# Ends of stages reordered in a two-block perceiver kernel: half products amid drains, value products two tiles ahead

**Profile.** How to read it: one execution, slowest core, us unless ns; L and a number is a source line. 1 busy time by engine, 2 the same in 40 slices (tenths; PEclk the granted TensorE clock), 3 DMA queues, 4 the chain that set the end, 5 groups by cost and what they waited for, 6 DMA issues and landing times.

```text
span 1772.6 us, 37833 instructions
## 1 busy us (share of the span) xinstructions
PE 1635.6 (92%) x16830; PEld 1312.3 (74%) x16830; DVE 940.7 (53%) x1377; ACT 644.9 (36%) x1136; POOL 191.2 (11%) x168
## 2 busy tenths in 40 slices
PE   6888789999889899998999999999979988889996
PEld 3634677888667688876888888888867777777885
DVE  5312774335337574462555555555545156468996
ACT  2211063334424411112333333333342511338982
POOL 1300520000000000030000000000003000074331
PEclk9999799999889899999999999999989989899998
DMA  5397001111010111102111111111120200069995
GB/s 213 133 358 291 1 25 54 48 48 54 24 49 4 49 48 48 48 25 79 38 55 55 56 55 55 55 50 31 33 78 3 74 4 4 25 239 382 411 403 192
DMA packets 60673, 172.57 MB, mean 97 GB/s; under 512 B 7280, under 2 KB 24192, under 8 KB 50016
## 3 DMA queue, kind: packets, MB, share of 16 engines
q1 hardware_dynamic: 53536, 153.86, 24.1%
q0 software_dynamic: 3664, 10.27, 1.5%
q10 hardware_dynamic: 3312, 6.03, 0.9%
HBM read 151.68 MB, written 18.39 MB: 96 GB/s over the span
## 4 chain that ended last, share of the span: by engine, by line
PE 78%; DVE 9%; issue 5%; ACT 3%; POOL 2%; DMA 1%; SPq 1%; ACTq 0%; DVEq 0%; POOLq 0%
PE PS L808 22%; PE PS L810 20%; PE PS L809 20%; PE PS L1208 2%; PE PS L1063 2%; PE PS L1177 2%; PE PS L960 1%; PE PS L1210 1%; PE PS L939 1%; DVE Wl L1820 1%; DVE bns L1755 1%; PE PS L1192 1%; PE PS L1077 1%; PE PS L1305 1%; POOL xs_dram L1722 1%
## 5 line engine op out<-in xcount | busy, mean ns | idle before, releaser
L808 PE MATMUL PS<-T1h,Wh 128*128 128x512 f32 x480 | 194.5, 405 | 18.7 <-DVE T1l L1833 11.7
L1686 POOL TENSOR_TENSOR rs<-ve,half 128x1 f32<-128x1 f32 (+1 forms) x64 | 46.7, 730 | 1380.6 <-DVE ve L1770 1054.5
L809 PE MATMUL PS<-T1l,Wh 128*128 128x512 f32 x480 | 192.2, 401 | 0.0
L810 PE MATMUL PS<-T1h,Wl 128*128 128x512 f32 x480 | 192.0, 400 | 0.0
L1820 DVE TENSOR_TENSOR Wl<-W,Wh 128x2048 fp32r<-128x2048 f32 x45 | 103.0, 2291 | 113.6 <-ACT Wh L1354 113.6
L808 PE MATMUL PS<-CTh,Wh 128*128 128x256 f32 x512 | 148.1, 289 | 0.6 <-ACT SCP L1559 0.6
L810 PE MATMUL PS<-CTh,Wl 128*128 128x256 f32 x512 | 144.8, 283 | 0.0
L809 PE MATMUL PS<-CTl,Wh 128*128 128x256 f32 x512 | 144.8, 283 | 0.0
L808 PE MATMUL PS<-Wh,B1h 128*128 128x512 f32 x336 | 132.7, 395 | 0.0
L2181 DVE COPY pool_area<-PS 128x512 f32<-128x512 f32 x64 | 44.3, 692 | 165.9 <-PE PS L810 165.9
L810 PE MATMUL PS<-Wh,B1l 128*128 128x512 f32 x336 | 130.9, 390 | 0.0
(11 more groups left out here) (349 smaller groups left out, 3481.9 us busy)
## 6 DMA issues: line engine op xcount, KB each, us to landing
W<-units_dram SPq DMA_DIRECT2D x54, 1024.0 KB, 5.0
pool_area<-units_dram SPq DMA_DIRECT2D x19, 1024.0 KB, 7.5
pool_area<-ctx_t_dram SPq DMA_DIRECT2D x32, 512.0 KB, 4.2
T1f<-ctx_dram SPq DMA_DIRECT2D x25, 512.0 KB, 7.0
SCP<-units_dram SPq DMA_DIRECT2D x9, 1024.0 KB, 8.0
H<-ctx_t_dram SPq DMA_DIRECT2D x15, 516.0 KB, 9.2
T1f<-ctx_t_dram SPq DMA_DIRECT2D x12, 516.0 KB, 7.9
xs_dram<-pool_area SPq DMA_DIRECT2D x23, 256.0 KB, 2.3
```

What stands on the lines that cost most here:

```text
L808: nc.tensor.matmul(out_, a[0], b[0], start=first, stop=False)
L809: nc.tensor.matmul(out_, a[0], b[1], start=False, stop=False)
L810: return nc.tensor.matmul(out_, a[1], b[0], start=False, stop=last)
L1686: nc.gpsimd.tensor_tensor(rs[:, t, 0:n], ve[:, t, 0:n], half[:, 0:n], ALU.pow).then_inc(power_ready, 1)
```

**Timings so far.**

| | before |
|---|---|
| median of 3 runs | 1776.09 us (1774.94 to 1777.99) |
| span of the profiled execution | 1772.6 us |
| TensorE busy | 1635.6 us, 92% |
| VectorE busy | 940.7 us, 53% |
| ScalarE busy | 644.9 us, 36% |
| chain that ended last | TensorE 78%, VectorE 9%, issue 5%, ScalarE 3% |

**Computes.**

```
x = x + L0_xattn(norm(x), ctx)     # one head; softmax(q k / sqrt(512)) v
x = x + L0_attn(norm(x))           # decay attention, proj, then an MLP 512 -> 2048 -> 512 with gelu
x = x + L0_ffn(norm(x))            # self attention in 16 heads of 32; then norm, 8 experts, relu, top 2 of 8
x = x + L1_xattn(norm(x), ctx)     # 16 heads, masked softmax
x = x + L1_attn(norm(x))           # 16 heads, scores + lam * (tanh(Q) J) tanh(K), causal softmax
x = x + L1_ffn(norm(x))            # shared gate/up/down and 8 experts, top 2 of 8
```

**Patch.**

- t3: the first group of the MLP's product h1 is placed ahead of the transposes of tiles 6 and 7, which on ScalarE are then scaled after that group's Gelu.
- t4, t7: the first group of k3 (k5) follows right behind the transposes of tiles 6 and 7, ahead of the second group of q3 (q5).
- t5: the keys of the context's last row (kl) go to that place; their values (vl) go behind the first batch's keys.
- s3 and s5 loops: the v products run two tiles ahead; the last tiles' transposes (t6, t8) alternate with single feature tiles of the next product (h2, sg), and the router's rows are done in halves.
- The weight splits on ScalarE and VectorE move to the places where their ring slot comes free: ahead of the last tiles' drains at t4, t5 and t7, and one tile earlier in the s5 loop.

The core of the diff, mostly TensorE's queue; the plan, ScalarE and VectorE are reordered in the same way:

```diff
+def values_at(t):
+
+    return [0, 1] if t == 0 else [2] if t == 1 else []
+
+
+def values_after(t):
+
+    return [t + 1] if 2 <= t < T - 1 else []
+
...
-            turn(project, "t3")
+            turn(project, "t3", lambda: feature_major(("h1", 0), wait_unit("1.w1.0"), T1, 0))
             for b in range(4):
                 w = wait_unit(f"1.w1.{b}")
-                for g in range(G):
+                for g in range(0 if b else 1, G):
                     feature_major(("h1", b), w, T1, g)
...
-            turn(mlp_out, "t4", lambda: feature_major(("q3",), wait_unit("2.q"), T1, 0))
+            turn(mlp_out, "t4", lambda: feature_major(("q3",), wait_unit("2.q"), T1, 0),
+                 second=lambda: feature_major(("k3",), wait_unit("2.k"), T1, 0))
             feature_major(("q3",), wait_unit("2.q"), T1, 1)
-            w = wait_unit("2.k")
-            for g in range(G):
-                feature_major(("k3",), w, T1, g)
-            w = wait_unit("2.v")
-            token_major(("v3", 0), w, T1, 0)
-            wait(("v3", 0))
-            wo3 = wait_unit("2.o")
-            for t in range(T + 3):
+            feature_major(("k3",), wait_unit("2.k"), T1, 1)
+            wv3 = wait_unit("2.v")
+            wait(("k3", G - 1, C - 1))
+
+            def hidden(m):
+                feature_major(("h2", 0), wait_unit("2.w1.0"), T1, 0, [m])
+
+            def attention_out(t):
+                wo3 = wait_unit("2.o")
+                wait(("o3", t))
+                token_major(("x3", t), wo3, T1, t)
+
+            for t in range(T + 1):
                 if t < T:
                     self_scores("s3", t, [(A0, A1)])
-                if t >= T:
-                    feature_major(("h2", 0), w1, T1, 0, [t - T + 1])
-                if 2 <= t < T + 2:
-                    wait(("o3", t - 2))
-                    token_major(("x3", t - 2), wo3, T1, t - 2)
-                if 1 <= t < T + 1:
+                if t >= 2:
+                    attention_out(t - 2)
+                for v in values_at(t):
+                    token_major(("v3", v), wv3, T1, v)
+                if t >= 1:
                     pe.wait_ge(prob_ready, prob["s3", t - 1])
                     wait(("v3", t - 1))
                     self_values("o3", t - 1, A2t, SCP[:, 2 + (t - 1) % 2, :])
-                if t + 1 < T:
-                    token_major(("v3", t + 1), w, T1, t + 1)
-                if t == T - 1:
-                    w1 = wait_unit("2.w1.0")
-                    wait(("t6", TG - 1))
-                    feature_major(("h2", 0), w1, T1, 0, [0])
+                for v in values_after(t):
+                    token_major(("v3", v), wv3, T1, v)
+                if t >= T - 1:
+                    if t == T - 1:
+                        wait(("t6", TG - 1))
+                    hidden(t - T + 1)
                 if t >= 3:
                     transpose_tile("t6", t - 3, xn, XNB["t6"])
-            wait(("t6", T - 1))
+            attention_out(T - 1)
+            for t in range(T - 2, T):
+                transpose_tile("t6", t, xn, XNB["t6"])
+                hidden(t - T + 4)
             for b in range(4):
                 if b == 0:
-                    per_token_rows("grow", T1, "wg")
+                    per_token_rows("grow", T1, "wg", groups=[0])
+                    wait(("t6", T - 1))
+                    per_token_rows("grow", T1, "wg", groups=[1])
                 w = wait_unit(f"2.w1.{b}")
                 for g in range(0 if b else 1, G):
                     feature_major(("h2", b), w, T1, g)
@@ -1128,20 +1166,22 @@
                         experts_out(t)
 
 
...
+            turn(experts_out, "t5", lambda: feature_major(("q4",), wait_unit("3.q"), T1, 0),
+                 second=lambda: last_product(("kl",), "3.k"))
+            feature_major(("q4",), wait_unit("3.q"), T1, 1)
+
+            wk = wait_unit("3.k")
             wait(("kl",))
             wait_banks(("klt",))
...
+                    if b == 0:
+                        last_product(("vl",), "3.v")
+                        wv = wait_unit("3.v")
                     context_values(b, ct, 0)
...
-            turn(lambda t: token_major(("x4", t), wo4, T1, t), "t7", lambda: feature_major(("q5",), wait_unit("4.q"), T1, 0))
+            turn(lambda t: token_major(("x4", t), wo4, T1, t), "t7", lambda: feature_major(("q5",), wait_unit("4.q"), T1, 0),
+                 second=lambda: feature_major(("k5",), wait_unit("4.k"), T1, 0))
             feature_major(("q5",), wait_unit("4.q"), T1, 1)
-            w = wait_unit("4.k")
-            for g in range(G):
-                feature_major(("k5",), w, T1, g)
-            wait(("k5", G - 1, C - 1))
+            feature_major(("k5",), wait_unit("4.k"), T1, 1)
+            wait(("q5", G - 1, C - 1))
...
             def output(t):
 
-                if 0 <= t < T:
-                    wait(("o5", t))
-                    token_major(("x5", t), wo5, T1, t)
-
-            for t in range(T + 3):
+                wo5 = wait_unit("4.o")
+                wait(("o5", t))
+                token_major(("x5", t), wo5, T1, t)
+
+            def gate(m):
+                feature_major(("sg",), wait_unit("5.gate"), T1, 0, [m])
+
+            def values_whole(t):
+                values_part(t, range(C))
+
+            normed = lambda t: H[:, t, :]
+            for t in range(T + 1):
                 if t < T:
-                    self_scores("s5", t, [(A0, A1), (QJ, A3)], lambda: output(t - 2))
+                    between = (lambda: values_whole(t + 1)) if t < 2 else (lambda: output(t - 2))
+                    self_scores("s5", t, [(A0, A1), (QJ, A3)], between)
                 else:
                     output(t - 2)
-                if t + 1 < T:
-                    values_part(t + 1, range(0, C // 2))
-                if 1 <= t < T + 1:
+                    gate(2)
+                if 1 <= t < T - 2:
+                    values_part(t + 2, range(0, C // 2))
+                if t >= 1:
                     pe.wait_ge(prob_ready, prob["s5", t - 1])
                     wait(("v5", t - 1))
                     self_values("o5", t - 1, A2t, SCP[:, 2 + (t - 1) % 2, :])
-                if t + 1 < T:
-                    values_part(t + 1, range(C // 2, C))
-                if t == T - 1:
-                    w1 = wait_unit("5.gate")
-                    wait(("t8", TG - 1))
-                if t >= T - 1:
-                    feature_major(("sg",), w1, T1, 0, [t - T + 1])
-                if 2 <= t < T + 2:
-                    transpose_tile("t8", t - 2, lambda t: H[:, t, :], XNB["t8"])
+                if 1 <= t < T - 2:
+                    values_part(t + 2, range(C // 2, C))
+                if T - 2 <= t < T:
+                    if t == T - 2:
+                        wait(("t8", TG - 1))
+                    gate(t - T + 2)
+                if t >= 2:
+                    transpose_tile("t8", t - 2, normed, XNB["t8"])
+            output(T - 1)
+            gate(3)
+            transpose_tile("t8", T - 1, normed, XNB["t8"])
+            per_token_rows("rrow", T1, "router", groups=[0])
             wait(("t8", T - 1))
-            per_token_rows("rrow", T1, "router")
+            per_token_rows("rrow", T1, "router", groups=[1])
...
-                        if n >= NTMP:
+                        if n < NTMP:
+                            act.wait_ge(dve_drained, J.drain["t3", T - TAIL - 1][1])
+                        elif n < 2 * NTMP:
+                            act.wait_ge(dve_drained, J.drain["t3", T - 1][1])
+                        else:
                             act.wait_ge(dve_drained, J.drain[ring[n - NTMP]][1])
...
-            for t in range(T):
+            for t in range(T - TAIL):
                 high_scaled("t3", t, T1h, v_("norm2"), None, ("d", T - 1))
+            high_after_func(("h1", 0), ACT.Gelu_apprx_tanh, v_("mb10"), [0])
+            for t in range(T - TAIL, T):
+                high_scaled("t3", t, T1h, v_("norm2"), None, ("d", T - 1), used=("h1", 0, 0, C - 1))
             next_after("1.proj")
...
             for t in range(T - TAIL):
                 high_scaled("t4", t, T1h, v_("g1"), v_("b1"), ("h1", 3, G - 1, C - 1))
+            next_after("1.w2.3")
             drain_features(("q3",), A0, groups=[0])
             for t in range(T - TAIL, T):
                 high_scaled("t4", t, T1h, v_("g1"), v_("b1"), ("h1", 3, G - 1, C - 1))
-            next_after("1.w2.3")
+            drain_features(("k3",), A1, groups=[0])
             drain_features(("q3",), A0, groups=[1])
             next_after("2.q")
-            drain_features(("k3",), A1)
...
             for t in range(T - TAIL):
                 high_transposes("t5", t)
+            next_after("2.w2.3")
+            act.wait_ge(last_in, 16)
+            nc.scalar.copy(clh[:, :], sc[:, 0:NCL]).then_inc(ct_high, 1)
             drain_features(("q4",), A0, scale=float(DK) ** -0.5, groups=[0])
             for t in range(T - TAIL, T):
```

(230 more changed lines are left out.)

27 lines of the change are left out of this document (15 added, 12 removed).

**Estimate beforehand.** TensorE was taken to bound the kernel (92% busy). Savings of about 9, 6 and 4 us of waits and 6 us of clock, 25 us in sum, gave 1752 us, 8 times in 10 between 1738 and 1766.

**Outcome.** The kernel now needs 1.6% less time.

The kernel with the change takes 1746.14 us (median of four runs, 1743.46 to 1748.12), against 1775.51 us of the kernel before in the same comparison: 29.4 us less, a ratio of 0.984 with a 95% interval of 0.9825 to 0.9855.

What follows compares the result with a forecast made beforehand.

Steps and rivals of the forecast that it cites:

- The three terms for waits: TensorE's waits: about 9 of 14.7 us for tiles' low parts, 6 of 12.2 for split weights, 4 at softmax starts.
- The term for the clock: Products behind each hole run at a lowered clock (0.57, 0.59); filling the holes was to save 6 us.
- Waits for the low parts of tiles: Products waiting for the low part of a transposed tile, 14.7 us in five waits: about 9 us were to go.
- Waits for splits: Products waiting for a split weight, 12.2 us in three waits: about 6 us were to go.
- The gate's weight: It leaves 4.25 us of 1503 to 1511 empty; its split moves one tile earlier and should come in time.
- the hole moves: At t3, tiles 6 and 7 drain behind h1's first half, uncovered: 4.63 us empty, little gain counted.
- the keys wait for the context: At t5, kl fills part of the hole, but the first keys then wait for the context's own split; no size.
- the softmax starts: Self attention's first softmax leaves 2.6 us of 512 to 520 empty; 4 us were to go at such starts.
- The slower outcome: Reordered ScalarE and VectorE queues delay TensorE, most at t3 and t5, and s5's second scores wait: 1782 us, chance 0.05.

**Why the prediction was right.**

The forecast was 1752 us (1738 to 1766), faster with 0.90; measured were 1746.14 us. The direction and the range held, but two parts of the sum were off, and in opposite directions. The three terms for waits, 19 us together, were too large: TensorE's idle time fell by 14.8 us, from 137.0 to 122.2. The term for the clock, 6 us, was too small: TensorE's busy time fell by 15.0 us. That the total of 25 us came as near to the 29.4 measured is in part luck.

- **Main cause: filled holes at two turns.** At the turns t4 and t7, TensorE had waited 4.6 and 2.3 us for the last tiles' low parts, and 1.4 us for k5's drain ahead of the next products. The first half of k3 and of k5 placed into these waits, alone in the kernel before, brought it from 1774.21 to 1757.75 us: 16.5 of the change's 29.4 us. In the change no wait for a tile's low part is left at either.
- **The clock, the term that was mis-sized.** The forecast counted 6 us for it over the whole kernel. It is nearly that at these two turns alone: with the waits kept but filled with useless matmuls, the kernel before took 4.4 to 5.2 us less (1769.03 us), while the products behind t4's wait took 33.0 us and not 35.8, and the granted clock there was 1.00 and not 0.74 to 0.83. In the change the same 16830 matmuls are busy for 15.0 us less, and the mean granted clock is 0.968 and not 0.958. That all of the 15.0 is clock wasn't tried. At t4 and t7 useless matmuls showed it, and at t3 in the kernel after: there they brought the 48 products behind the hole from 12.65 to 11.2 us. The two levels are 1.2 and 2.4 GHz, and a window between 0.5 and 1.00 holds some of both. The Trainium skill, "TensorE: Matmul & The Clock Gate", Part 1, says that the gate on TensorE's clock is set by how busy the engine has recently been; the runs with useless matmuls agree, since nothing but the engine's activity was changed there.
- **Waits for the low parts of tiles, a term that held.** Expected were some 9 of 14.7 us; 6.0 us are left, 8.7 less.
- **Waits for splits, a step that missed.** Expected were 6 of the 12.2 us of waits for a split weight. None carries that name any more, but 11.3 us of waits for splits stand at the same places, so 0.9 us went: 5.6 us for the split context, ahead of the first keys; 1.9 us ahead of the keys of the context's last row, whose split begins on ScalarE at 780.15 us, released by its DMA; 1.7 us ahead of the first h2 tile; and 2.1 us ahead of the gate. For the last three the profile names no cause, but each ends 0.10 us behind the split that the product needs.
- **The gate's weight, the plainest case of that miss.** Its split was to come in time. ScalarE cast the high part at 1459.90 us, but VectorE's half of the split ran only from 1468.64 to 1470.93, in its queue behind the drains of an output tile and of tile 6's scores, and the first gate product started at 1471.03: a wait of 2.1 us, where it was 3.6. The 4.25 us that the forecast put down to this weight were misread as well: 2.2 us of them lay ahead of the gate, 2.0 us were values waiting, most of it for the softmax.
- **t3: the hole moves.** Expected, and so it is: TensorE now waits 6.0 us, since tile 6 can be scaled only after the Gelu of h1's first group (it starts at 273.77 us). TensorE's idle time from this turn to the end of the MLP stayed at 9.0 us, and the stretch gained 0.5 us.
- **t5: the keys wait for the context.** Expected, and measured with 5.6 us and a clock of 0.57 behind it; the wait for the last row was not expected. The idle time stayed (10.4 and 10.5 us); the stretch gained 1.2 us. With all four turns changed and the loops left as they were, the kernel took 1755.82 us, only 1.9 less than with t4 and t7 alone.
- **Loops and the ends of t6 and t8.** The rest: the kernel with all turns, but the loops and these ends as before, stands 0.0056 of the time above the full change, 9.9 us. Expected were 4 us at the softmax starts. From the end of k3 to the third tile's scores of s3 it is 14.8 us and not 21.4, since two value products now stand between the first two scores; 2.1 of these 6.6 us are lost again, as the value product behind them runs at the lower clock and takes 5.1 us and not 3.0. At the end of t6 the wait of 3.0 us for its last tile is gone, and of 3.3 us for the next product's weight 1.7 are left. In the s5 loop no idle time went (14.5 us before, 14.6 after); its 3.2 us are products that took less time, at a granted clock of 0.94 and not 0.88.
- **The slower outcome** (1782 us by queues reordered to TensorE's harm) had its mechanism at t3 and t5, 6.0 and 5.6 us, and these replaced holes of about the same size. In s5 it came to 0.8 us, a new wait of the second tile's scores for VectorE's drain of the first.

**What to carry to other kernels.**

Price a hole of a busy TensorE at its wait and the slow products behind it: at t4 the wait was 4.6 us and the slow products cost 2.85 us more. Fill it with work whose inputs are long done and whose drains come after those that the wait is for: k3's half group did that, while h1's half at t3 put its own Gelu drains ahead of the tiles it was to hide, and gained nothing to speak of. Useless matmuls in a hole that can't be filled won the clock's part where they fitted into it: they saved 4.4 to 5.2 us at t4 and t7. At t5, where they started late and outlasted the hole, they delayed the first keys by 4.3 us. And where a list of waits names no cause, look at what ended just before: three waits of 1.7 to 2.1 us that seemed to have none ended 0.10 us behind a split.

**What was not expected of the hardware.**

Adding 26 matmuls made the kernel faster, by a ratio of 0.9975 (0.9965 to 0.9985). TensorE's busy time over the kernel then was 1634.1 us with 16856 matmuls, against 1635.6 us with 16830.
